# A quarter of the ramp's input transposes moved to DMA, and a quantised second weight row prepared late

### What does this kernel compute?

```python
def _quant_per_tensor(x):
    scale = jnp.maximum(jnp.max(jnp.abs(x)) / QMAX, EPS)
    return jnp.clip(jnp.round(x / scale), -QMAX, QMAX).astype(jnp.int8), scale

def _quant_per_channel(w):
    scale = jnp.maximum(jnp.max(jnp.abs(w), axis=1) / QMAX, EPS)
    return jnp.clip(jnp.round(w / scale[:, None]), -QMAX, QMAX).astype(jnp.int8), scale

def _dyn_quant_linear(x, w, b):
    qx, sx = _quant_per_tensor(x)
    qw, sw = _quant_per_channel(w)
    acc = jnp.matmul(qx.astype(jnp.int32), qw.T.astype(jnp.int32))
    return acc.astype(jnp.float32) * (sx * sw) + b

x = x + jnp.tanh(g_xattn[0]) * wkv(layernorm(x), ctx)
h = gelu(_dyn_quant_linear(layernorm(x), w1, b1))      # w1: 4096 x 1024
x = x + jnp.tanh(g_ffn[0]) * _dyn_quant_linear(h, w2, b2)   # w2: 1024 x 4096
```

### What was edited?

In the ramp, tiles 0 and 1 of batches 1 to 7 are rounded into the place of the batch before, which is no longer read, and transposed from there by DMA; tiles 2 and 3 of these and all four of batch 0 stay on TensorE. GpSimd normalises the fourth tile of every batch, and has one tiny operation right after its first all-reduce. Of w2, the first turn now rounds and transposes one row tile in place of two; the last row tile gets a buffer of its own (`W2G`), is loaded and measured in the first turn, and is rounded and transposed in the last turn with row tile 6. Each later row tile comes one turn later. The first loads of h for the second layer move from groups 1 and 7 of the last turn to groups 5, 9 and 10. The combined matrices are formed by columns of w2's row tiles in place of blocks of its inner dimension. In the first block of the second layer ScalarE seeds a sum ahead of scaling the next block's parts, and GpSimd's bias additions begin only when the first block's combined inputs are formed.

```diff
@@ -158,6 +159,12 @@
 
         def h_ramp(tb):
             return arena[:, bass.ds(A_W - 2048 + tb * XS, 2048)].rearrange("p (i s) -> p i s", i=G0)
+
+        def x_stage(tb, t):
+            return arena[:, bass.ds(A_W + (tb - 1) * XS + t * D, D // 2)].bitcast(BF16)
+
+        def pe_tile(tb, t):
+            return t if isinstance(tb, int) and tb == 0 else NT + 2 * (tb - 1) + t - 2
 
         w1T0 = words(E_W, 2048).bitcast(BF16).rearrange("p (g c i) -> p g c i", g=G0, c=NC)
...
+                def transpose_x(tb, t):
+                    sp.wait_ge(qd_ready, 2 * (tb - 1) + t + 1)
+                    if tb > 1:
+                        sp.wait_ge(xq_tr[t], 16 * (tb - 1))
+                    sp.sem_inc(sp_steps, 1)
+                    sp.dma_start_transpose(xqT(tb)[:, :, t * P:(t + 1) * P], x_stage(tb, t)).then_inc(xq_tr[t], 16)
+
+                for t in range(2):
+                    transpose_x(1, t)
                 for tb in range(NTB - 2):
+                    for t in range(2):
+                        transpose_x(tb + 2, t)
                     store_ramp(tb, tb % 4)
                     if tb == 4:
+                        for t in range(2):
+                            sp.wait_ge(xq_tr[t], 16 * 5)
                         for m in (4, 5):
                             sp.dma_start(W1F[m % 2], w1[m * P:(m + 1) * P, :]).then_inc(w1_ld[m % 2], 16)
...
                             load_w1(j + 4, jj % 2)
-                        if first and tg in (1, 2):
-                            u = 2 * jj + tg - 1
-                            transpose_w2(u, u // 4, u % 4)
-                        if not first and tg == 1:
-                            transpose_w2(G0 * q + jj, q, jj)
-                        if first and tg == 2 and jj == 1:
-                            load_w2(1)
+                        if tg == 1 and jj:
+                            transpose_w2(G0 * (q - 1) + jj - 1, q - 1, jj - 1)
+                        if tg == 1 and jj == 0 and not first:
+                            transpose_w2(G0 * (q - 1) - 1, q - 2, G0 - 1)
+                        if first and tg == 3 and jj == 1:
+                            for k in range(4):
+                                sp.dma_start(W2G[k], w2[ROW_G * P:, k * D:(k + 1) * D]).then_inc(w2g_ld, 16)
                         if tg == 2 and jj == 3:
-                            load_w2(q + 1)
+                            load_w2(q)
 
                 def load_h_part(B, q8):
...
+                    if n in (2, 3, 4, 5):
+                        transpose_w2(22 + n, ROW_G, n - 2)
+                    if n in (6, 7, 8, 9):
+                        transpose_w2(22 + n, 6, n - 6)
+                    if n == 5:
+                        sp.wait_ge(w2_b, 28)
                         for q8 in range(3):
                             load_h_part(0, q8)
-                    if 3 <= n < 7:
-                        transpose_w2(25 + n, 7, n - 3)
-                    if n == 7:
+                    if n == 9:
+                        for s in h_st[0:2]:
+                            sp.wait_ge(s, H_ST_LAST + 2 * 16)
+                        for q8 in range(4, 8):
+                            load_h_part(0, q8)
+                    if n == 10:
                         for s in w2_tr:
                             sp.wait_ge(s, 16 * 2 * NC)
                         load_h_part(0, 3)
-                        sp.wait_ge(w2_b, 4 * NC)
-                        for q8 in range(4, 7):
-                            load_h_part(0, q8)
-                        for s in h_st[0:2]:
-                            sp.wait_ge(s, H_ST_LAST + 2 * 16)
-                        load_h_part(0, 7)
 
...
@@ -572,6 +604,7 @@
 
                 pool.wait_ge(am_ready, 1)
                 nc.gpsimd.partition_all_reduce(ams, amr, P, RMAX).then_inc(amr_ready, 1)
+                nc.gpsimd.tensor_scalar(pool_word, magic_c, 1.0, 0.0, ALU.mult, ALU.add)
 
                 def round_w1(m, slot, k, done):
                     pool.wait_ge(w1_inv, m + 1)
...
+                                            ).then_inc(xn_pool, 1)
+
+                pool.wait_ge(x2_st, 16 * 7)
+                pool.wait_ge(x2_st7, 16)
+                pool.wait_ge(q_coef, 1)
+                normalise(NT - 1)
+                normalise(2 * NT - 1)
+                for tb in range(NTB - 2):
+                    pool.wait_ge(gelu, G0 * tb + 1)
+                    normalise(NT * tb + AHEAD + NT - 1)
+                for t in range(2):
+                    pool.wait_ge(xq_tr[t], 16 * (NTB - 2))
                 round_w1(0, 0, 0, 0)
                 round_w1(1, 1, 1, 0)
 
@@ -593,11 +643,8 @@
                     if isinstance(q, int) and jj == 0:
                         round_w1(2, 0, 2, 1)
                     round_w1(G0 * (q - 1) + jj + 3, (jj + 1) % 2, (jj + 3) % G0, 2 * (q - 1) + (jj + 1) // 2 + 1)
-                    if isinstance(q, int):
-                        for u in (2 * jj, 2 * jj + 1):
-                            round_w2(u, u // 4, u % 2, u % 4, u // 2)
-                    else:
...
                 for k in range(4):
-                    round_w2(28 + k, 7, k % 2, k, 14 + k // 2)
+                    round_w2(24 + k, 2, iw2g, W2G[k], k % 2, 12 + k // 2)
+                for k in range(4):
...
                 for k in range(AHEAD):
-                    normalise(k)
+                    if k % NT != NT - 1:
+                        normalise(k)
                 act.wait_ge(q_coef, 2)
                 with act.Fori(0, NTB - 2) as tb:
                     for i in range(G0):
                         ramp_gelu(tb, i)
-                        normalise(NT * tb + i + AHEAD)
+                        if i < NT - 1:
...
                 def block_act(B, more):
+                    first = isinstance(B, int) and B == 0
+                    if first:
+                        seed(B)
                     if more:
                         scale_h(B + 1, (0, 1))
-                    seed(B)
+                    if not first:
+                        seed(B)
                     if more:
                         scale_h(B + 1, (2, 3))
                     copy_e5(B)
...
+                    else:
+                        dve.wait_ge(xn_ready, 3 * tb + t + 1)
+                    xt = arena[:, bass.ds(A_W + NT * D * tb + t * D, D)]
+                    return nc.vector.tensor_scalar(dst, xt, MAGIC, -MAGIC, ALU.add, ALU.add)
+
+                def round_pe(tb, t):
+                    ge(dve, xq_T, pe_tile(tb, t) - 1)
+                    rounded(qb[:, t % 2, :], tb, t).then_inc(qb_ready, 1)
+
+                def round_dma(tb, t):
+                    rounded(x_stage(tb, t), tb, t).then_inc(qd_ready, 1)
 
                 def evict_x(tb, t):
...
-                    k = NT * (tb + 1)
-                    evict_x(tb + 1, 0)
-                    round_x(k + 2, 2)
-                    evict_x(tb + 1, 1)
-                    round_x(k + 3, 3)
+                    round_pe(tb + 1, 2)
+                    round_pe(tb + 1, 3)
+                    evict_x(tb + 1, 2)
                     ramp_max(tb, 0)
-                    evict_x(tb + 1, 2)
                     if more:
-                        round_x(k + 4, 0)
+                        round_dma(tb + 2, 0)
                     else:
                         prep_w1(0, 0, 0, 1)
+                    evict_x(tb + 1, 3)
                     ramp_max(tb, 1)
-                    evict_x(tb + 1, 3)
                     if more:
-                        round_x(k + 5, 1)
+                        round_dma(tb + 2, 1)
                     else:
                         prep_w1(1, 1, 1, 1)
                     ramp_max(tb, 2)
                     ramp_max(tb, 3)
 
-                round_x(0, 0)
-                round_x(1, 1)
+                round_pe(0, 0)
...
 
+                def prep_w2g():
+
+                    dve.wait_ge(w2g_ld, 64)
+                    c = am2[:, ROW_G:ROW_G + 1]
+                    for k in range(4):
+                        last = nc.vector.tensor_reduce(am2g[:, k:k + 1], W2G[k], axis=AX, op=ALU.max,
+                                                       apply_absolute_value=True)
+                    own(last)
+                    dve.sem_inc(dve_steps, 1)
+                    own(nc.vector.tensor_reduce(c, am2g, axis=AX, op=ALU.max))
+                    w_scales(c, sw2[:, ROW_G:ROW_G + 1], iw2g).then_inc(w2_inv, 1)
+
                 def turn_dve(q, jj):
                     if isinstance(q, int) and jj == 0:
                         prep_w1(2, 0, 2, 2)
                     prep_w1(G0 * (q - 1) + jj + 3, (jj + 1) % 2, (jj + 3) % G0, 2 * (q - 1) + (jj + 1) // 2 + 2)
                     for tg_ in range(NG):
                         group_max(NG * (G0 * (q - 1) + jj) + tg_, tg_)
-                        if tg_ == 0 and isinstance(q, int) and jj % 2 == 0:
-                            prep_w2(jj // 2)
-                        if tg_ == 0 and not isinstance(q, int) and jj == 0:
```

(91 more changed lines are left out.)

52 lines of the change are left out of this document (27 added, 25 removed).

### Where does the old version spend its time?

One profiled execution on the slowest core, in us unless ns is written; L12 is line 12 of the kernel. 1 busy time (PEld: TensorE's weight loads), 2 busy tenths in 40 slices (PEclk: granted clock), 3 DMA queues, 4 the chain that ended last, 5 costly groups with the idle time before them and its releaser, 6 DMA issues.

```text
span 1244.6 us, 18350 instructions
## 1 busy us (share of the span) xinstructions
PE 1086.8 (87%) x5425; PEld 593.4 (48%) x5425; DVE 937.1 (75%) x1205; ACT 639.1 (51%) x952; POOL 394.6 (32%) x352
## 2 busy tenths in 40 slices
PE   2767677777569898999999999986999999999998
PEld 1656566666535443444444444432444444444443
DVE  5999999999778664546465564598878878887883
ACT  3788888886679532233333333335345445445530
POOL 2564565545400143232332333301113112211311
PEclk9988888788869998999999999998999999999999
DMA  7234445243013499999888898975677767667752
GB/s 270 94 140 174 182 156 201 107 164 135 31 64 110 142 285 267 290 280 292 280 253 273 245 280 243 319 254 194 238 276 280 245 246 291 246 240 275 277 185 102
DMA packets 183122, 268.37 MB, mean 216 GB/s; under 512 B 70272, under 2 KB 135856, under 8 KB 181040
## 3 DMA queue, kind: packets, MB, share of 16 engines
q1 hardware_dynamic: 183088, 267.97, 64.4%
HBM read 151.54 MB, written 100.66 MB: 203 GB/s over the span
## 4 chain that ended last, share of the span: by engine, by line
PE 57%; DVE 17%; issue 10%; ACT 4%; DMA 4%; POOL 3%; SPq 2%; DVEq 0%; POOLq 0%; ACTq 0%
PE psum L1432 26%; PE psum L1401 21%; DVE arena L875 5%; PE psum L1445 4%; PE psum L1375 4%; DVE arena L880 3%; DMA arena<-in_L_ffn_w_dram 2%; PE psum L1309 2%; DVE am L1085 1%; DVE bns L898 1%; SPq L346 1%; ACT arena L684 1%; POOL arena L545 1%; DVE hmax L1098 1%; POOL arena L510 1%
## 5 line engine op out<-in xcount | busy, mean ns | idle before, releaser
L1401 PE MATMUL psum<-arena 128*128 128x512 bf16 x1776 | 388.9, 382 | 12.8 <-ACT arena L803 8.3
L1432 PE MATMUL psum<-arena 128*128 128x512 f16 x1520 | 330.9, 379 | 3.5 <-ACT arena L840 3.5
L1401 PEld LDWEIGHTS psum<-arena 128*128 128x128 bf16 x1776 | 174.5, 98 | 226.8 <-issue 11.1
L803 ACT ACTIVATE arena<-psum,cols,sc 128x1024 f32<-128x1024 f32 x111 | 133.7, 1204 | 269.2 <-PE psum L1401 232.0
L1432 PEld LDWEIGHTS psum<-arena 128*128 128x128 f16 x1520 | 148.6, 98 | 183.1 <-ACT arena L840 4.0
L1098 DVE TENSOR_REDUCE hmax<-arena 128x1024 f32 (+1 forms) x111 | 133.5, 1217 | 106.2 <-ACT arena L803 105.8
L823 ACT ACTIVATE arena<-arena,one 128x1024 f32<-128x1024 f32 x125 | 152.4, 1237 | 81.3 <-DMA arena<-h_spill 76.6
L618 POOL TENSOR_TENSOR arena<-arena 128x1024 f32<-128x1024 f32 x32 | 85.2, 2676 | 300.6 <-DMA arena<-x_spill 292.8
L875 DVE TENSOR_TENSOR_SCAN arena<-dec,psum 128x511 f32<-128x511 f32 x128 | 148.3, 1200 | 0.0
L1309 PE MATMUL psum<-identf,arena 128*128 128x128 f32 x513 | 82.9, 314 | 71.5 <-DVE arena L880 40.7
L1178 DVE TENSOR_SCALAR arena<-arena 128x1024 f16<-128x1024 f32 x128 | 108.0, 848 | 42.5 <-ACT arena L823 42.4
(11 more groups left out here) (130 smaller groups left out, 1142.7 us busy)
## 6 DMA issues: line engine op xcount, KB each, us to landing
arena<-h_spill SPq DMA_DIRECT2D x128, 512.0 KB, 4.7
h_spill<-arena SPq DMA_DIRECT2D x112, 512.0 KB, 4.2
arena<-in_ctx_dram SPq DMA_DIRECT2D x16, 1024.0 KB, 11.8
x_spill<-arena SPq DMA_DIRECT2D x8, 2048.0 KB, 6.6
arena<-in_L_ffn_w_dram SPq DMA_DIRECT2D x32, 512.0 KB, 4.8
arena<-in_L_ffn_w_dram SPq DMA_DIRECT2D x8, 2048.0 KB, 9.8
arena<-x_spill SPq DMA_DIRECT2D x32, 512.0 KB, 5.4
out_dram<-arena SPq DMA_DIRECT2D x32, 512.0 KB, 2.7
```

What stands on the lines that cost most here:

```text
L803: nc.scalar.activation(HST[slot].rearrange("p (a s) -> p a s", a=2), psum[:, 2 * (slot % 2):2 * (slot % 2) + 2, :], ACT.Gelu, scale=sc1[:, ...
L1401: last = nc.tensor.matmul(bank(2 * (slot % 2) + h), W1S[jj][:, c, :], xqT(2 * tg_ + h)[:, c, :], start=(c == 0), stop=(c == NC - 1))
L1432: last = nc.tensor.matmul(bank(k), lhs[:, i, :], rhs[:, i, :], start=(i == 0 and not onto), stop=(i == KH - 1), skip_group_check=onto)
```

### What were the times without the change?

| what | us |
|---|---|
| median of three runs (lowest, highest) | 1246.46 (1245.32, 1249.62) |
| profiled execution, its time | 1246.42 |
| profiled execution, its span | 1244.6 |
| TensorE busy, VectorE busy in the span | 1086.8, 937.1 |
| ScalarE busy, GpSimd busy in the span | 639.1, 394.6 |
| 390 to 430 us (ramp): TensorE, VectorE, ScalarE, GpSimd busy | 38.38, 32.55, 30.76, 2.31 |
| one normalisation of a tile on ScalarE, one GELU of 512 tokens in the ramp | 1.234, 0.773 |
| one rounding of a tile of x, one copy out of a transposed tile on VectorE | 0.682, 0.682 |
| largest absolute value of one 4096-wide row tile of w2 on VectorE | 4.43 |
| DMA transpose of a 128 x 1024 tile, 400 to 560 us, issue to landing (median) | 5.0 |

### What was predicted before the run?

TensorE was taken to set the ramp's pace, at 8.69 us a batch. Gains of 6.2 + 1 + 4 + 4 + 1 - 2 = 14 us led to a forecast of 1232.0 us, between 1221 and 1241.

### Faster or slower?

The edit saved 1.6% of the run time.

The kernel after takes 1226.99 us (median of 4 runs, 1226.21 to 1228.27), the kernel before 1247.36 us beside it (1245.32 to 1249.62): a ratio of 0.984, 95% interval 0.982 to 0.986. That is 20.4 us less; the two profiled executions differ by 18.3 us of span (1244.6 and 1226.3). The title counts too few transposes: 14 of 32 tiles of x move to DMA.

A forecast was written before the change was run, and what follows sets the result against it.

The forecast's parts named there:

- Two of four transposes off TensorE: Ramp: two of four transpose groups leave TensorE in seven batches, 7 x 0.89 = 6.2 us gained.
- late rounding: Ramp: VectorE rounds tile 2 about 2.0 us into a batch, TensorE wants it after 1.73; 2 us lost over seven batches.
- GpSimd's share starts the ramp 1 us sooner: Ramp start: GpSimd's share of the work lets the ramp begin about 1 us sooner.
- TensorE's wait for the first transposed weight tile: Ramp's end: the 4.5 us wait should mostly go, as early GpSimd work takes up a first-use cost; 4 us gained.
- Half of w2's pieces out of the first turn: First turns: half the w2 pieces leave and the reduction comes later, cutting TensorE's waits for GELUs; 4 us gained.
- First block of the second layer: Second layer's start, TensorE idle 9.7 us: seeding first and holding GpSimd back gives 2 us.
- later loads of h: Second layer's start: loading h later takes back 1 us of the 2 us gained there.
- The strongest way to the other side: DMA transposes, sharing a queue with stores, land 3 us late each batch; later h loads delay second layer 10 us: 1255 us.

### Why was the prediction right in sum and wrong in its parts?

The prediction was 1232 us, between 1221 and 1241; measured were 1227.0. The main cause of the gain is not in the ramp. It is the turns: TensorE no longer stands, nor runs at a lower clock, while two rows of w2 go through the first turn. They took 398.6 us before and 385.1 after, and w2's new schedule alone, in the kernel before, gave 11.6 of these 13.5 us (time 1237.2 in place of 1246.7 us). The second cause is one small GpSimd operation behind the all-reduce, which alone took the kernel before from 1246.7 to 1238.6 us.

That the sum landed in its range is partly luck. The ramp was to give 5.2 us (6.2 + 1 - 2) and cost 2.0, the turns were to give 4 us and gave 13.5: a miss of 7.2 us one way and one of 9.5 the other. The rest was to give 5 us and gave 7.6.

- Two of four transposes off TensorE, -6.2 us with 2 us lost to a late rounding: wrong, about 0. A batch took 8.94 us in place of 8.69, and with the whole ramp put back as before the kernel took 1226.0 us, no more than with the new one. The prediction saw the late rounding (2.0 us into a batch, wanted at 1.73) and charged it once, as 0.3 us a batch; the three parts of 0.6 us that it gave for the 2.0 add up to 1.8, and by the rows they are 0.77, 0.68 and 0.68. It is a ring: the rounding waits for the last maximum, that for the last GELU, that for a normalisation and the third product of the same batch, and these for the transpose that the rounding releases. TensorE stood 0.96 us in each of six batches. With this one rounding ahead of the last maximum the ramp fell from 70.9 to 63.8 us and the kernel to 1219.7 us; from the coefficients to the turns that is 6.1 us less than with the old ramp, so the expected 6 us were there and one place in VectorE's order withheld them.
- GpSimd's share starts the ramp 1 us sooner: wrong sign, +1.6 us (0.8 and 1.1 us in two other kernels with the same ramp start). GpSimd's first operation after the all-reduce starts 6.69 us late, so tile 3 of the first batch is normalised at 355.9 us, when it holds up the rounding.
- TensorE's wait for the first transposed weight tile, -4 us: right, -4.5 us with only GpSimd's one-word operation added to the kernel before, and for the reason given, a late first start on GpSimd. Its further 2.6 us in the turns were missed: in the 10 us from 430 us, around the wait of 4.5 us, the granted clock was 0.83, and with the word it was 1.00; behind the longest wait within the turns it was 0.66, and with the word 0.83.
- Half of w2's pieces out of the first turn, -4 us: right in direction, the term most undersized, 11.6 us. The trace before had 8.3 us of idle there, of which the prediction took about half to stay; all of it went. The other 3.3 us of the 11.6 are clock: in 480 to 500 us the granted clock was 0.83, a mix of its two levels 2.4 and 1.2 GHz, after 5.5 us of idle, and the longest product took 634 ns in place of 379. With the idle gone the clock stays at 1.00. The last 1.9 of the 13.5 us are the clock behind the wait ahead of the turns, and go with that wait. The prediction's path was wrong too: it had the GELUs hang on VectorE in w2's reductions. ScalarE stood 24.8 us for stores of h and 7.6 us for VectorE. As to why: a load of 2 MB, a transpose issued behind it (7.20 us in SyncE's queue) and a store of h behind both, while VectorE waits for the load and SyncE for roundings. With VectorE standing 6.0 us for the same load in the kernel after, TensorE lost nothing. Five extra DMA transposes in the kernel after lengthened the turns by 0.5 us, the old order of w2's reduction and transposes by 1.7, the last row's load and reduction at the earlier places of the second row by nothing, all together by 7.0 us (1233.0 us). So there is slack for each but not for the sum; that it is the slack of ScalarE's four slots for h is read from the waits. The kernel before with the one-word operation has turns 10.9 us longer than the kernel after; the 3.9 of these that don't come back stay open.
- First block of the second layer, -2 us, and later loads of h, +1: right in direction, both undersized. With w2's new schedule and the old first block the second layer started 1.4 us later and took 2.8 us longer than before, 4.2 us in all, and the new first block took 7.3 us off that; together -4.5 us for the stage and +1.4 us ahead of it (among the kernels with this schedule that stretch varied from 10.3 to 13.0 us, so this part is not firm). How the 7.3 us divide between the block's two parts was not run. The seed no longer waits behind scalings whose data is in flight (TensorE's wait for it fell from 3.67 to 0.67 us), and VectorE no longer works beside GpSimd: two f16 additions took 5.47 us with it and 1.29 without. The Trainium skill, page "SBUF — State Buffer", section "SBUF: two separate sides", says that VectorE and GpSimd share one pair of ports, which whichever starts first holds for its whole instruction, so that an operation of VectorE with two SBUF inputs waits out one of GpSimd that reads SBUF. The trace agrees: GpSimd's two additions took 5.11 us in the same stretch.
- The strongest way to the other side, transposes that land 3 us late in each batch and a second layer held back 10 us: it did not occur. A DMA transpose in the ramp landed in 3.1 us in the median (3.0 to 4.8), where 5.0 were counted on. Its price was added up wrongly as well: 7 x 3 and 10 us on top of 1232 give 1263 us, not 1255.

### What carries over to other kernels?

Before counting what leaves a busy engine, follow the released work around the loop once: if the engine's next piece depends on its own earlier piece in the same turn, the ring's length is the floor, and the cheapest cure is the place of one instruction in another engine's order (here 7 us). In one queue that issues loads, transposes and stores, add up what stands ahead of the store that frees the producer's buffer; parts that each cost 0 to 1.7 us here cost 7.0 together. And price idle time of TensorE with the clock that follows it: here 8.3 us of waits in the turns, with 4.5 us ahead of them, lengthened the turns by 13.5.

### What did the runs show of the hardware?

- The first ordinary GpSimd operation after a partition all-reduce started about 7 us late, once, wherever it stood. In the nine kernels with one right behind the first all-reduce it started 6.7 to 7.3 us after its end (7.07 us in the kernel before plus one one-word operation, 6.69 after); in the kernel before, where 80 us lie between, it started at 427.5 us, 7.1 us after its coefficient. The second all-reduce did the same: before, it ended at 840.28 us and the first bias addition began 7.41 us later. One throw-away operation on one word right behind the first all-reduce took the late start off the path.
- The issue of a DMA transpose took 1.23 us at the least, and held SyncE for 7.20 us behind a load of 2 MB in flight, until about the time when the load landed (6.22 us behind the same bytes when extra transposes, the old order and the earlier load were put into the kernel after together); everything behind it in the queue waited too.
- The DMA engines were as busy in the first two turns after (98.0% of 432 to 544 us) as before (96.0%) and carried more (33.4 for 31.5 MB). A high DMA share was no sign of what bound here.
